# Joining the row stages of each graph layer into one program per engine

### What is the reference?

```python
xn = _layernorm(x, axis=-1)
x = x + _L0_gnn_ref(xn, src, dst, ...) + _L0_mix_ref(xn[None], ...)[0]     # edge softmax + linear attention, MLP
x = x + _L0_ffn_ref(_layernorm(x, axis=-1)[None], ...)[0]                  # MLP on the best half of the rows
xn = _layernorm(x, axis=-1)
x = x + _L1_gnn_ref(xn, edge_weight, W, b, src, dst) + _L1_mix_ref(xn[None], ...)[0]  # edge sums + linear attention, MLP
x = x + _L1_ffn_ref(_layernorm(x, axis=-1)[None], ...)[0]                  # two of eight experts
```

### What was edited?

All row stages ahead of the first walk become one program (`first_layer`), and all between the walks another (`second_layer`). The scatters of a layer are one loop on GpSimd without stops at stage borders (`Turns`): 1 turn beside the sort, 12 in layer one, 33 in layer two. Positions are worked out in five batches of columns (170, 408, 204, 238, 544) in place of two (306, 1258); three have moved behind later stages. Attention rows and the MLP behind them (in layer two also the merge between them) become one loop that works on up to three chunks at once. Rows are no longer copied to a staging tile ahead of the transposes, the attention sums stay in one PSUM bank instead of being added up by DVE, gains are folded into the weights, and the selection of rows tests two bits in each round (16 rounds for 31). Loops over chunks are written out.

```diff
-HEAD_COLS = 306
+HEAD_COLS = 170
+HEAD_TURNS = 1
+FIRST_TURNS = 12
...
+        class Turns:
...
+            def sp(self, sp, first, n):
+                def turn(i):
+                    for h in range(2):
+                        at = self.at + first * 2 * SLOT + h * SLOT
+                        cols = bass.ds(i * (2 * SLOT) + at, SLOT)
+                        if not (isinstance(i, int) and self.at + first == 0):
+                            sp.wait_ge(sent[h], i * (16 * SLOT) + 8 * (self.at + first * 2 * SLOT))
+                        sp.dma_start(slot_rec[:, h, :, :], spill_rec[1][:, cols, :]).then_inc(self.filled[h], 16)
+                        sp.dma_start(slot_pos[:, h, :], spill_pos[1][:, cols]).then_inc(self.filled[h], 16)
...
+        def first_layer(edge, turns, batches):
...
+                    @block.sync
+                    def _(sp):
+                        done = 0
+                        for i, (first, n, before) in enumerate(batches):
+                            take = min(turns, before) - done
+                            mv.sp(sp, done, take)
+                            done += take
+                            sp.wait_ge(pos_done, i + 1)
+                            sp.dma_start(spill_pos[1][:, first:first + n], posi[:, first:first + n]).then_inc(spilled, 16)
+                            sp.wait_ge(spilled, 16 * i + 16)
+                        if done < turns:
+                            mv.sp(sp, done, turns - done)
...
+                    @block.vector
...
+                        for k in range(NC):
+                            dve.wait_ge(e_done, k + 1)
+                            dve.wait_ge(a_mm, k)
+                            dve.scalar_tensor_tensor(k_sb..., psK[0:B, :], 0.0, e_sb[0:B, :], ALU.max, ALU.add).then_inc(k_done, 1)
+                            until = len(todo) * (k + 1) // NC
+                            while at < until:
+                                p, b = todo[at]
+                                p.blocks(b, 2)
...
+                        dve.wait_ge(pos_done, len(batches))
+                        dve.wait_ge(stored, 16 * 6)
+                        dve.wait_ge(spilled, 16 * len(batches))
+                        dve.tensor_copy(nshift[:, :], ones[0:B, 0:CH]).then_inc(rows_free, 1)
+                        st = Steps(dve, own)
+                        for t in range(NC + 3):
+                            s = t - 3
...
+                            if s >= 0:
+                                dve.wait_ge(y_mm, s + 1)
+                                norm.moments(dve, st, CH, both_halves(psY[s % 2]))
+                            if t:
+                                norm.solve(dve, st)
+                            if 1 <= t <= NC:
+                                dve.scalar_tensor_tensor(nshift[:, :], ...).then_inc(norm_b, 1)
+                            if t < NC:
+                                dve.wait_ge(e2, t + 1)
+                                dve.wait_ge(m_mm, t)
+                                dve.scalar_tensor_tensor(qT..., psR[:, 0:KF * TOK], 0.0, e_sb..., ALU.max, ALU.add).then_inc(q_done, 1)
+                            if s >= 0:
...
+                                st.mark(dve.tensor_tensor(chunk_of(X, s), chunk_of(X, s), tmp[:, :, :], ALU.add))
+                            if t < NC:
+                                dve.wait_ge(m_mm, t + 1)
+                                dve.wait_ge(x1_done, t)
+                                messages(dve, st, u, z, psM).then_inc(u_done, 1)
...
+                                norm.moments(dve, st, 0, [u[:, b, :] for b in range(CH)])
...
+        def second_layer(edge_l, turns, batches):
...
+                    @block.sync
+                    def _(sp):
+                        done = 0
+                        for i, (first, n, before) in enumerate(batches):
+                            take = min(turns, before) - done
+                            mv.sp(sp, done, take)
+                            done += take
+                            sp.wait_ge(pos_done, i + 1)
+                            sp.dma_start(spill_pos[1][:, first:first + n], posi[...]).then_inc(stored, 16)
+                            sp.wait_ge(stored, 16 * i + 16)
+                        mv.sp(sp, done, turns - done)
...
+                        dve.wait_ge(pos_done, len(batches))
+                        dve.wait_ge(stored, 16 * len(batches))
...
+                        dve.tensor_copy(nshift[:, :], ones[0:B, 0:CH]).then_inc(rows_free, 1)
...
+            first_layer(edge, FIRST_TURNS, [(HEAD_COLS, 408, HEAD_COLS // (2 * SLOT) - HEAD_TURNS), (HEAD_COLS + 408, 204, 16)])
...
+        left = EC // (2 * SLOT) - HEAD_TURNS - FIRST_TURNS
+        second_layer(edge["l"], left, [(first, n, first // (2 * SLOT) - HEAD_TURNS - FIRST_TURNS) for first, n in ((782, 238), (1020, 544))])
```

More of the change, by code:

```diff
@@ L174, in piece, with scratch_of @@
             return part if dt == F32 else part.bitcast(dt)
+        def scratch_of(get, n):
+            return (get(2 * n).rearrange("p (a n) -> p a n", a=2), get(2 * n, U16).rearrange("p (a n) -> p a n", a=2), get(n + n % 2, BF16))
+        WIDE = 442
         pos = piece(EC)
         posi = piece(EC, I32)
-        run = piece(2 * EC).rearrange("p (a n) -> p a n", a=2)
-        same = piece(2 * EC, U16).rearrange("p (a n) -> p a n", a=2)
+        scratch = scratch_of(piece, WIDE)
         blkf = piece(EC, BF16)
-        one_ = piece(EC, BF16)
@@ L182, in gps_kernel, with own_room @@
-        cls, base, pace = piece(NB + 1), piece(NB + 1), piece(2)
+        q_all = words[0:B, 0:NB * SMALL].rearrange("p (b n) -> p b n", n=SMALL)
+        k_all = words[0:B, NB * SMALL:2 * NB * SMALL].rearrange("p (b n) -> p b n", n=SMALL)
+        reused = [0]
+        def own_room(p, n, after=False):
+            if after:
+                reused[0] += n
+                assert reused[0] <= room_held
+                return words[0:p, reused[0] - n:reused[0]]
+            return piece(n)[0:p, :]
@@ L184, in gps_kernel, with __init__ @@
+        room_held = taken[0]
+        cls, base, pace = sb(ctx, "cls", [P, NB + 1]), sb(ctx, "base", [P, NB + 1]), sb(ctx, "pace", [P, 2])
         class Places:
-            def __init__(self, dve, steps, blk, base, pos, posi, first, n):
-                self.dve, self.st, self.cols, self.n = dve, steps, slice(first, first + n), n
+            def __init__(self, dve, steps, blk, base, pos, posi, first, n, origin, scratch):
+                self.dve, self.st, self.n = dve, steps, n
+                self.cols, self.at = slice(first, first + n), slice(first - origin, first - origin + n)
@@ L203, in blocks @@
                     st.mark(dve.tensor_copy(self.base[:, bass.ds(b + i, 1)], run[:, i, w - 1:w]))
-                    st.mark(dve.copy_predicated(self.pos[:, self.cols], same[:, i, 0:w], run[:, i, 0:w]))
+                    st.mark(dve.copy_predicated(self.pos[:, self.at], same[:, i, :], run[:, i, :]))
                 st.all()
@@ L418, in _ @@
                             st(dve.memset(scan[:, :], 1.0))
[L419 to L422, removed]
+                            for first in range(0, EC, WIDE):
+                                every = Places(dve, st, blkd, base_d, scan, blki, first, min(WIDE, EC - first), 0, scratch)
+                                with loop(dve, NC, st, 10) as t:
+                                    every.blocks(t * 2, 2)
+                                every.finish(pos_done)
                     @block.tensor
@@ L494, in gps_kernel, with __init__, pool @@
         moved = [0]
[L496 to L502, removed]
-            with ExitStack() as c:
[L505 to L515, removed]
+        class Turns:
+            def __init__(self, name, turns):
+                self.at, self.turns = moved[0], turns
+                self.filled = [sem(f"{name}_filled{h}") for h in range(2)]
+                self.settled = sem(name + "_settled")
+                moved[0] += 2 * SLOT * turns
+            def sp(self, sp, first, n):
[7 more added lines that the diff above has]
+                        sp.dma_start(slot_pos[:, h, :], spill_pos[1][:, cols]).then_inc(self.filled[h], 16)
+                if self.at + first == 0:
+                    turn(0)
+                    first, n = 1, n - 1
+                if n:
+                    with loop(sp, n) as i:
+                        turn(i)
+            def pool(self, pool):
+                with loop(pool, self.turns) as i:
+                    for h in range(2):
+                        pool.wait_ge(self.filled[h], i * 32 + 32)
+                        settle(pool, cell[0:1, 0:1], self.settled, i * 2 + h)
+                        for j in range(SLOT):
+                            pool.indirect_dma_start(
+                                out=rec_d[1], out_offset=bass.IndirectOffsetOnAxis(ap=slot_pos[:, h, j:j + 1], axis=0),
+                                in_=slot_rec[:, h, j, :], in_offset=None).then_inc(sent[h], 16)
```

(184 more changed lines are left out.)

1162 lines of the change are left out of this document (731 added, 431 removed).

### What did one profiled run look like?

The page is one execution under the profiler, slowest core; times in us unless marked ns, Lnnn a source line. Parts: engine busy times, 40 slices in busy tenths (PEclk is TensorE's granted clock), DMA queues, the critical chain, the costliest instruction groups (busy, mean ns, idle before and its releaser), DMA issues. The chain is left out here.

```text
span 7271.4 us, 122250 instructions
## 1 busy us (share of the span) xinstructions
PE 4961.1 (68%) x21506; PEld 3570.3 (49%) x21507; DVE 3930.4 (54%) x14449; ACT 2082.7 (29%) x4849; POOL 4767.6 (66%) x5589
## 2 busy tenths in 40 slices
PE   0472444889999999980796755975656555555499
PEld 0241343555666666660684443854444434443287
DVE  8783666666667777774342244543333333333455
ACT  7230133444555555540453321310000000000154
POOL 0487537777777777766676663767777777777300
PEclk9985677999999999995898986987787888788699
DMA  3101000444444444430000100023333333333200
GB/s 89 40 2 12 2 7 16 117 116 116 116 116 116 116 116 116 116 91 3 15 3 20 27 5 12 3 53 106 106 106 106 106 106 106 106 106 106 62 17 18
DMA packets 504317, 493.90 MB, mean 68 GB/s; under 512 B 374099, under 2 KB 401227, under 8 KB 503499
## 3 DMA queue, kind: packets, MB, share of 16 engines
q0 software_dynamic: 200192, 432.72, 21.7%
q1 hardware_dynamic: 170980, 48.81, 3.3%
q10 hardware_dynamic: 133095, 11.86, 1.4%
HBM read 462.74 MB, written 30.23 MB: 68 GB/s over the span
## 5 line engine op out<-in xcount | busy, mean ns | idle before, releaser
L1163 POOL DMA_INDIRECT XN<-table,XN x3128 | 2980.7, 953 | 831.7 <-issue 705.0
L487 POOL DMA_INDIRECT records<-slot_rec,slot_pos x1564 | 1603.5, 1025 | 466.6 <-issue 466.6
L1472 PE MATMUL gcn_psE<-XN,gcn_pE 128*125 x3520 | 1171.3, 494 | 830.8 <-SPq L1143 823.2
L1472 PEld LDWEIGHTS gcn_psE<-XN,gcn_pE 128*125 128x125 f32 x3520 | 819.9, 243 | 1182.2 <-issue 1030.5
L1297 PE MATMUL gat_psE<-XN,gat_pE 128*125 x3520 | 871.0, 390 | 3.4 <-ACT gat_pE L1350 2.9
L1500 DVE TENSOR_TENSOR X<-X,gcn_psE 125x256 f32 x440 | 185.3, 421 | 1191.0 <-PE gcn_psE L1472 1189.5
L1297 PEld LDWEIGHTS gat_psE<-XN,gat_pE 128*125 128x125 f32 x3520 | 631.4, 189 | 83.4 <-issue 4.6
L73 POOL TENSOR_TENSOR cell<-cell 1x1 int32<-1x1 int32 x874 | 169.2, 194 | 734.7 <-DMA slot_pos<-spill_pos 675.6
L544 ACT ACT_TABLE_LOAD x3 | 3.8, 1283 | 2083.2 <-PEq L115 2083.2
L1488 DVE TENSOR_SCALAR gcn_pE<-iota_n,gcn_lk,gcn_rec 128x125 f32<-128x125 f32 x1760 | 505.6, 359 | 16.1
L1281 PE MATMUL gat_psS<-XN,gat_kTs 25*125 25x512 f32 x880 | 494.7, 641 | 9.4 <-ACT XN L1326 1.9
(11 more groups left out here) (379 smaller groups left out, 8129.9 us busy)
## 6 DMA issues: line engine op xcount, KB each, us to landing
XN<-table,XN POOLq DMA_INDIRECT x3128
records<-slot_rec,slot_pos POOLq DMA_INDIRECT x1564
XN<-records SPq DMA_DIRECT2D x782, 6.0 KB, 1.7
gat_rec<-records ACTq DMA_DIRECT2D x440, 6.0 KB
gcn_rec<-records ACTq DMA_DIRECT2D x440, 6.0 KB, 1.8
table<-XN SPq DMA_DIRECT2D x5, 1250.0 KB
table<-sums_prod ACTq DMA_DIRECT2D x25, 250.0 KB
out_x<-X SPq DMA_DIRECT2D x25, 250.0 KB
```

Of the source, the lines that this page charges most:

```text
L487: pool.indirect_dma_start(out=rec_d[self.which], out_offset=bass.IndirectOffsetOnAxis(ap=slot_pos[:, h, j:j + 1], axis=0), in_=slot_rec[:, ...
L1163: pool.indirect_dma_start(out=rows_t[:, s, j, :], out_offset=None, in_=table, in_offset=bass.IndirectOffsetOnAxis(ap=rec_g[:, s, j, 1:2].b ...
L1472: last = pe.matmul(psE[d][0:B, 0:D], pE[:, d, j, :], rows_t[:, slot_of(g), j, :].rearrange("p a w -> p (a w)"), start=(j == 0), stop=(j == ...
```

### How long did it take before?

| | us |
|---|---|
| median of 3 runs (7271.16 to 7283.01) | 7279.56 |
| the profiled execution's own time | 7273.05 |
| its span | 7271.4 |
| first record scatter | 195.2 |
| first matmul of attention rows, layer one | 679.2 |
| first matmul of the MLP behind them | 1010.6 |
| first gather of the first walk | 1249.4 |
| last sums matmul of the first walk | 3250.4 |
| first matmul of the feed-forward step, layer one | 3498.3 |
| last MLP matmul before the second walk | 4807.5 |
| first and last matmul of the second walk | 4825.2, 6809.3 |

### Faster or slower?

New time over old: 0.9757, so faster.

The changed kernel takes 7098.22 us (median of 8 runs, 7095.11 to 7108.91) against 7279.25 us before (8 runs): a ratio of 0.9757, 95% interval 0.9746 to 0.9767, 181 us less. That is more than twice the 80 us that were forecast, and outside the range. The profiled executions lie nearer together, 7273.05 before and 7111.6 after; some 20 us of the 181 are the place of these two executions among their runs.

The account below looks back on a forecast made before the run. It took the spill wait and joined rows to bound layer one, GpSimd's scatters layer two: 7280 - 45 (first walk earlier) - 35 (second walk) = 7200 us, range 7120 to 7255; faster 0.90, same 0.03, slower 0.07.

Parts of the forecast that it names:

- the 80 us that were forecast: Whole kernel: first walk starts 45 us earlier, second walk's matmuls another 35, so 7280 becomes 7200 us.
- The walks would not change: Edge walks behind the row stages stay as they are; time changes only by how much earlier each starts.
- held back by the last position spill: Layer one: attention rows wait for the spill behind all SyncE's slot loads; the last load needs 22 of 24 half turns.
- near 470 as expected: Layer one: sums stage, about 225 us after 45 us of normalization from near 200, ends near 470 us.
- 27 iterations of about 15.5 us: Layer one's joined loop: DVE work some 10.5 us each, about 15.5 with PE/ACT ping-pong; 420 us, to 1185.
- The way to a slower time: Layer one: joined iteration lasts 13 + 8 us, first walk starts near 1352, total 7347 us; slower given 0.07.
- GpSimd, not the rows, would set the end: Layer two: rows wait near 4045, then need about 500 us; GpSimd ends at 4785, second walk's matmuls start near 4790.
- the hold-up of scatters by position scans: Scatters beside position work: half turn 33.1 us against 21.7; excess put on compare and predicated copy, 0.550 + 1.568 us per block.
- 1527 us were forecast for the scatters between the walks: Layer two: 66 half turns at 21.7 are 1432 us, plus about 95 for scans, from 3258 to 4785.
- a price of 21.7 us for a free half turn: GpSimd: 17 scatters of 0.968 us plus 0.299 us issue, with settling step, cost about 21.7 us.
- The start of layer one's joined loop was put at 765 us: Layer one: about 8 half turns done by 470 us; 14 more at 21.7 put the start near 765.
- 10 for the copies: Behind layer one's joined loop, ending at 1185: with the copies the first walk starts near 1205 instead of 1249.

### Why was the prediction right in its direction and less than half in its size?

The main cause of the 181 us: both walks start earlier, the first by 91 us (first gather at 1158.5 in place of 1249.4), and the second by a further 73 (from the end of the first walk to the second's first matmul 1502 us in place of 1575). In layer one the part from attention rows to the walk takes 429 us joined, 570 as two programs (679.2 to 1249.4 before, 729.9 to 1158.5 after), and it begins 51 us later. No run separates the joining from the lighter rows of the change: DVE was busy for 388 us of this part before and for 234 after. Between the walks it is GpSimd's scatters that no longer stop at stage borders, where they had stood still for 253 us; 102 scatters that moved there from layer one take back most of this. Putting three such stops back, 98 us in all, made the kernel 104 us slower, while starting the joined rows there 184 us later changed nothing (7098.13 us).

Point by point:

- The walks would not change. Right: 2002 and 1985 us on both sides.
- The joined loop of layer one would be held back by the last position spill, behind all slot loads of SyncE. Right: DVE waits 186.1 us for that spill. With the spill moved ahead the kernel took 6925.74 us, 172 less. The attention sums ended near 540 us, not near 470 as expected; the wait for the spill covered this miss.
- The joined loop of layer one would have 27 iterations of about 15.5 us, 420 in all. Right in the sum, 418, with some luck in the terms: the program has 28 turns, the 25 chunks follow one another by 16.1 us, and DVE is busy for 8.2 us of a turn, not 10.5. The way to a slower time, 21 us for each turn, did not come.
- Between the walks GpSimd, not the rows, would set the end. Right: moving four turns of scatters from layer one to there left the time at 7091.82 us, since layer two gave back nearly all that layer one won.
- **The term that failed is the hold-up of scatters by position scans.** The prediction took all of the compare's and the predicated copy's time as time that GpSimd loses, and left out the scan between them. In the old kernel (1258 columns, scans of 2.82 us, copies of 1.57, 33.1 us for a half turn of 17 scatters that takes 21.5 free) the sum fitted by chance: there 60 of the some 95 us that scatters lost in layer one fell on those begun inside a scan. A scatter waits for the end of the one operation that runs when it begins and ends about 0.8 us behind it, so shorter operations leave it less to lose. The prediction carried its price to narrow operations in proportion. But a half turn took 26.1 us beside scans of 1.05 and copies of 0.61 us, and 22.3 beside 0.63 and 0.38. So 1527 us were forecast for the scatters between the walks, 95 of them hold-up, and they took 1468, 49 of them hold-up; 13 us more came from a price of 21.7 us for a free half turn. Doing compare and copy twice there, 95 us of DVE work, added 5 us to the scatters and 11 to the time, with intervals that overlap.
- The start of layer one's joined loop was put at 765 us (its own terms, 470 us and 14 half turns of 21.7, add up to 774). It began at 730, partly by the same term: ten half turns were done by 470, not eight. The other part is that the scans began later than forecast, at 283 us and not near 245, so that four of the ten ran at 22 us each, nearly undisturbed.
- Smaller: the walk begins 11 us after the joined loop, not 20; the second walk's first matmul comes 25 us after the last scatter, not 5. So 35 us for the start of the loop, 59 for the scatters between the walks and 10 for the copies, less 20 for the second walk's start, come to 84 us; the forecast of 80 us fell short of the traces' 161.5 by 81.5.

What stays open: how much of layer one's gain is due to joining the two programs and how much to their lighter work; and which operations of the rows took the other half of the 49 us of hold-up between the walks, as scans and predicated copies account for 24. Some 20 us of the 181 lie between executions and are not found in a stage.

The Trainium skill, page "SBUF — State Buffer", section "Who interferes with whom", says that DVE in a two-port mode takes a pair of ports that GpSimd needs, for a whole instruction, and that the one that comes second is blocked fully until it ends. The trace agrees that the second waits for the end of the instruction: scatters begun inside scans of 2.82 us took 2.4 us in place of 0.96 and ended 0.77 us behind the scan. No run shows in which mode scans and copies run. A sum of DVE's time is no price for this wait, as 95 us that cost 5 show.

### What carries over to other kernels?

When an engine off to the side runs through several stages, find for each stage which of the two ends it, by a run that delays one alone; here rows ended layer one and scatters layer two, so scatters moved from layer two into the shade of layer one's rows are worth nearly their full time: with the spill moved ahead the kernel took 6925.74 us, and with 16 turns in layer one in place of 12 besides, 6778.02, another 148 for some 172 us of scatters. A wait at the end of an in-order queue waits for all that stands ahead of it: one spill placed behind five more turns of loads cost 172 us. A contention measured with long operations must not be scaled by total time to short ones: look at single instructions, before and after, for what one waits for and how long.

### What did the runs show of the hardware?

A scatter of 128 records takes 0.96 us and 0.30 us of issue when nothing disturbs it, the same in both kernels. A scatter that begins while DVE runs a scan or a predicated copy with more than 0.2 us left ends 0.77 to 0.80 us (medians) behind that operation; one that begins just ahead of a scan is not held. So the hold-up falls much faster than the length of DVE's operations: 54% more time for a half turn beside scans of 2.82 us and copies of 1.57, 21% beside 1.05 and 0.61, 4% beside 0.63 and 0.38. The joined loop of layer one took 418 us in the changed kernel and 402 with the spill moved ahead, with the same instructions. The stretch of this loop, first of the changed kernel, then with the spill ahead, columns as in the table of stretches above:

```profile
730.00:1148.00 418.00, 322.36 (x1246) 240.95 (x1246) 230.51 (x852) 162.08 (x247) 30.20 (x32) 0.77 0.00 1
```

```profile
553.00:955.00 402.00, 306.07 (x1246) 230.80 (x1246) 231.69 (x851) 161.94 (x246) 166.97 (x178) 0.80 0.02 2
```

DVE and ACT are busy for the same time, PE for 16 us less, at a mean granted clock of 0.80 in place of 0.77, between the levels 0.5 (1.2 GHz) and 1 (2.4 GHz). The idle time of PE ahead of the loop, 197 us in the first and 23 in the second, does not decide this: with 8 turns in layer one PE was idle for 26 us, and the loop took 416 us at a clock of 0.77; with the stops back between the walks it was idle for 198 us, and the loop took 411 at 0.78. What does decide it stays open.
